# The projection of an attention block started with batch 0 alone, its weights and taps laid out ahead

### What does this kernel compute?

```python
def _gn(v, G=4, eps=1e-05):
    g = v.reshape(B_, G, C_ // G, H_, W_)
    m = jnp.mean(g, axis=(2, 3, 4), keepdims=True)
    s = jnp.var(g, axis=(2, 3, 4), keepdims=True)
    return ((g - m) / jnp.sqrt(s + eps)).reshape(v.shape)

def _mcl(x, Wm, b):                       # one 256x256 matrix for each channel
    return jnp.einsum('bcgw,cfg->bcfw', x, Wm) + b[None, :, :, None]

# _conv(x, w, b, 3): 8 channels to 8, 7 taps along the width
q = _rope(split_heads(_conv(_mcl(x, Wq, bq), q_conv_w, q_conv_b, 3)))
k = _rope(split_heads(_conv(_mcl(x, Wk, bk), k_conv_w, k_conv_b, 3)))
v = split_heads(_conv(_mcl(x, Wv, bv), v_conv_w, v_conv_b, 3))
# softmax(q k^T / sqrt(256)) v, one more projection, then
# x = x + attention(gn(x)); x = x + experts(gn(x))
# x = x + sphere_conv(gn(x)); x = x + sphere_conv(gn(x))
```

### Which lines change?

One block, `front`, takes the place of `load_consts`, `phase_project`, `build_conv_weights` and `load_rope`. The first loads are the weights of channel 0 and then batch 0 of `x`; the statistics of batch 1 are taken between VectorE's bias additions. The channels go in the order 0, 1, 2, 3 of batch 0, then alternately one of batch 1 and one of batch 0, and last 4 to 7 of batch 1; five slots hold the split weights. The projection weights reach the kernel with their contraction axis on the partitions, so no transpose is left; their low part is now made by GpSimd, between the low parts of the rows. Stores have four slots instead of two, PSUM three. The taps come laid out from the host, and taps, constants and rotation table are loaded inside the loop of stores. What only goes (the four old functions, shown above in the kernel) is cut to its heads here.

```diff
-def load_consts(nc, g, eye, own, taps, bt, weights, biases, tab):
...
-def phase_project(nc, x, wqkv, bqkv, zd, eye, t):
+def front(nc, x, wqkv, bqkv, zd, t, T, conv_t, cb, conv_b, consts):
...
+        PER = C // 2
+        LAG = PER
+        order = [(0, c) for c in range(LAG)]
+        for c in range(C):
+            order += [(1, c)] + ([(0, c + LAG)] if c + LAG < C else [])
+        SW, SR, SX, SZ, SP_ = LAG + 1, 2, 2, 4, 3
...
+        X = g.sb("x", [P, B, C, FH, W])
+        Wr = g.sb("wr", [P, SR, FH, 3, H])
+        Wt = [g.sb(f"wt_{k}", [P, SW, FH, 3, H], F32R) for k in ("high", "low")]
...
+        z = g.sb("z", [P, SZ, 3, H])
...
+        pz = g.ps("pz", [P, SP_, 1024])
...
+                def load_weights(c):
+                    if c >= SR:
+                        sp.wait_ge(w_low, c - SR + 1)
+                    for j in range(3):
+                        sp.dma_start(Wr[:, c % SR, :, j], wqkv[j][:, c]).then_inc(w_in[c % SR], 16)
+                def load_x(b, k):
+                    src = x[b, 2 * k:2 * k + 2].rearrange("c (h p) w -> p (c h) w", p=P)
+                    sp.dma_start(X[:, b, 2 * k:2 * k + 2].rearrange("p c h w -> p (c h) w"), src).then_inc(x_in[b][k], 16)
+                def load_bias(half):
+                    for j in range(3):
+                        src = bqkv[j][half * PER:(half + 1) * PER].rearrange("(o c) f -> o (c f)", o=1).partition_broadcast(P)
+                        sp.dma_start(bias[:, j, half * PER:(half + 1) * PER].rearrange("p c f -> p (c f)"), src.rearrange("p o f -> p (o f)"))\
+                          .then_inc(b_in[half], 16)
+                load_weights(0)
+                for k in range(C // 2):
+                    load_x(0, k)
+                load_weights(1)
+                load_bias(0)
+                for k in range(C // 2):
+                    load_x(1, k)
+                load_weights(2)
+                load_weights(3)
+                load_bias(1)
+                for n in range(NB):
+                    if n == 4:
+                        sp.dma_start(T[:, :, :].rearrange("p j x -> p (j x)"), conv_t).then_inc(taps_in, 16)
+                        sp.dma_start(cb[:, :, :].rearrange("p j x -> p (j x)"), conv_b.partition_broadcast(P).rearrange("p o x -> p (o x)")).then_inc(taps_in, 16)
+                    if 6 <= n < 6 + len(consts):
+                        dst, src = consts[n - 6]
+                        sp.dma_start(dst, src).then_inc(consts_in, 16)
+                    if n == 24:
+                        zz = zd.rearrange("b c w j f -> (b c) w (j f)")
+                        sp.wait_ge(set_up, 1)
+                        for lo, hi in ((0, CW_HALO), (CW_HALO + W, ZROWS)):
+                            sp.dma_start(zz[:, lo:hi], zero[:, :].rearrange("p (o f) -> p o f", o=1).broadcast_to([B * C, hi - lo, 3 * H])).then_inc(pad_out, 16)
+                    if n in (8, 12, 16, 20):
+                        load_weights(2 + n // 4)
+                    b, c = order[n // WT]
+                    q = n % WT
+                    sp.wait_ge(z_ready, n + 1)
+                    dst = zd[b, c:c + 1, CW_HALO + q * P:CW_HALO + (q + 1) * P]
+                    sp.dma_start(dst.rearrange("o w j f -> (o w) (j f)"), z[:, n % SZ].rearrange("p j f -> p (j f)")).then_inc(z_out[n % SZ], 16)
+                for s in range(SZ):
+                    sp.wait_ge(z_out[s], NB // SZ * 16)
+                sp.wait_ge(pad_out, 32)
+                sp.wait_ge(consts_in, 16 * len(consts))
...
+                def low_weights(c):
+                    pool.wait_ge(w_high, c + 1)
+                    nc.gpsimd.tensor_tensor(Wt[1][:, c % SW], Wr[:, c % SR], Wt[0][:, c % SW].bitcast(F32), ALU.subtract).then_inc(w_low, 1)
+                def low_rows(k):
+                    pool.wait_ge(x_full, k + 1)
+                    nc.gpsimd.tensor_tensor(xn[1][:, k % SX], xf[:, :], xn[0][:, k % SX].bitcast(F32), ALU.subtract).then_inc(x_low, 1)
+                nc.gpsimd.memset(zero[:, :], 0.0).then_inc(set_up, 1)
+                nc.gpsimd.memset(avg[:, :], 1.0 / P).then_inc(set_up, 1)
+                low_weights(0)
+                low_weights(1)
+                for k in range(len(order)):
+                    low_rows(k)
+                    if k in WHEN:
+                        low_weights(WHEN[k])
+            @block.scalar
+            def _(act):
+                def high_weights(c):
+                    act.wait_ge(w_in[c % SR], (c // SR + 1) * 16 * 3)
+                    if c >= SW:
+                        act.wait_ge(z_done, (place(1, c - SW) + 1) * WT)
+                    nc.scalar.copy(Wt[0][:, c % SW], Wr[:, c % SR]).then_inc(w_high, 1)
+                def root(b):
+                    act.wait_ge(summed[b], 3)
+                    nc.scalar.activation(of("b", b), of("v", b), ACT.Sqrt).then_inc(rooted[b], 1)
+                def normalise(k):
+                    b, c = order[k]
+                    if k >= SX:
+                        act.wait_ge(z_done, (k - SX + 1) * WT)
+                    if k:
+                        act.wait_ge(x_low, k)
+                    col = slice(b * GROUPS + c // CPG, b * GROUPS + c // CPG + 1)
+                    for dst in (xn[0][:, k % SX], xf[:, :]):
+                        ins = nc.scalar.activation(dst, X[:, b, c], ACT.Identity, bias=t["nbias"][:, col], scale=t["rstd"][:, col])
+                    ins.then_inc(x_full, 1)
+                high_weights(0)
+                high_weights(1)
+                root(0)
+                act.wait_ge(normal[0], 1)
+                for k in range(len(order)):
+                    if k == LAG:
+                        root(1)
+                        act.wait_ge(normal[1], 1)
+                    normalise(k)
+                    if k in WHEN:
+                        high_weights(WHEN[k])
+            @block.tensor
+            def _(pe):
+                def average(b, k):
+                    pe.wait_ge(summed[b], k)
+                    nc.tensor.matmul(ps[:, 0:GROUPS], avg[:, :], of("a", b), start=True, stop=True).then_inc(averaged[b], 1)
+                pe.wait_ge(set_up, 2)
+                average(0, 1)
+                average(0, 2)
+                for n in range(NB):
+                    k, q = divmod(n, WT)
+                    b, c = order[k]
+                    if q == 0:
+                        pe.wait_ge(x_low, k + 1)
+                        pe.wait_ge(w_low, c + 1)
+                    if n >= SP_:
+                        pe.wait_ge(z_ready, n - SP_ + 1)
+                    for n0, n1 in ((0, 512), (512, 3 * H)):
+                        for h in range(FH):
+                            for a, v in TERMS:
+                                ins = nc.tensor.matmul(pz[:, n % SP_, n0:n1], xn[a][:, k % SX, h, q * P:(q + 1) * P],
+                                                       Wt[v][:, c % SW, h].rearrange("p j f -> p (j f)")[:, n0:n1],
+                                                       start=(h == 0 and (a, v) == TERMS[0]), stop=(h == FH - 1 and (a, v) == TERMS[-1]))
+                    ins.then_inc(z_done, 1)
+                    if n == STAT_AT + 1:
+                        average(1, 1)
+                    if n == STAT_AT + 2:
+                        average(1, 2)
...
+                def measure(b, c, h):
+                    if c % 2 == 0 and h == 0:
+                        dve.wait_ge(x_in[b][c // 2], 16)
+                    nc.vector.bn_stats(st[:, b, c * FH + h], X[:, b, c, h]).then_inc(bn_done, 1)
+                def first_sum(b):
+                    dve.wait_ge(bn_done, (b + 1) * C * FH)
+                    k = CPG * FH
+                    for q in range(GROUPS):
+                        link(nc.vector.bn_aggr(mv[:, b, q], st[:, b, q * k:(q + 1) * k].rearrange("p k s -> p (k s)")))
+                    link(nc.vector.tensor_copy(of("a", b), mv[:, b, :, 0]))
+                    dve.sem_inc(summed[b], 1)
...
+                for c in range(C):
+                    for h in range(FH):
+                        measure(0, c, h)
+                first_sum(0)
+                second_sum(0)
+                variance(0)
+                scales(0)
+                for n in range(NB):
+                    b, c = order[n // WT]
+                    if n == 0:
+                        dve.wait_ge(b_in[0], 16 * 3)
+                    if c == PER:
+                        dve.wait_ge(b_in[1], 16 * 3)
+                    if n >= SZ:
+                        dve.wait_ge(z_out[n % SZ], n // SZ * 16)
+                    dve.wait_ge(z_done, n + 1)
+                    nc.vector.tensor_tensor(z[:, n % SZ], pz[:, n % SP_, 0:3 * H].rearrange("p (j f) -> p j f", j=3), bias[:, :, c], ALU.add).then_inc(z_ready, 1)
+                    if 1 <= n <= C:
+                        for h in range(FH):
+                            measure(1, n - 1, h)
+                    if n == STAT_AT:
+                        first_sum(1)
+                    if n == STAT_AT + 1:
```

(94 more changed lines are left out.)

174 lines of the change are left out of this document (15 added, 159 removed).

### What does the profiler show before the change?

One profiled execution on the slowest core, in us unless ns is written; L12 is line 12 of the kernel. 1 busy time (PEld: TensorE's weight loads), 2 busy tenths in 40 slices (PEclk: granted clock), 3 DMA queues, 4 the chain that ended last, 5 costly groups with the idle time before them and its releaser, 6 DMA issues. The chain is left out here.

```text
span 2521.6 us, 37031 instructions
## 1 busy us (share of the span) xinstructions
PE 2158.0 (86%) x13484; PEld 1468.0 (58%) x13484; DVE 1413.8 (56%) x2130; ACT 983.6 (39%) x1819; POOL 1013.5 (40%) x684
## 2 busy tenths in 40 slices
PE   1984869999976999987969989989999958995898
PEld 1874754444375444433448768768778745764676
DVE  3443446777535677742434444444454458995995
ACT  1220004555500455542335435445355324532551
POOL 2220034776203476722313323223233236872893
PEclk9997878999987899998979999999999988998899
DMA  5563940111094011107442432332432329745781
GB/s 184 195 207 113 234 133 22 51 39 39 18 233 129 22 51 39 43 18 261 160 170 90 148 121 100 137 138 84 153 138 100 122 64 234 204 120 144 215 227 61
DMA packets 144745, 312.80 MB, mean 124 GB/s; under 512 B 21691, under 2 KB 35771, under 8 KB 136379
## 3 DMA queue, kind: packets, MB, share of 16 engines
q1 hardware_dynamic: 116442, 267.95, 34.5%
q10 hardware_dynamic: 28160, 43.00, 5.3%
HBM read 226.31 MB, written 71.99 MB: 118 GB/s over the span
## 5 line engine op out<-in xcount | busy, mean ns | idle before, releaser
L866 DVE TENSOR_REDUCE at_nm<-at_ps_a 128x1 f32<-128x512 f32 x512 | 326.3, 679 | 178.2 <-PE at_ps_a L720 178.2
L1279 DVE TENSOR_TENSOR ml_f_low<-ml_f,ml_f_high 128x512 fp32r<-128x512 f32 x128 | 177.1, 1384 | 398.3 <-ACT ml_f_high L1254 398.3
L1328 POOL TENSOR_TENSOR ml_ht_low<-ml_hf,ml_ht_high 128x512 fp32r<-128x512 f32 x128 | 166.1, 1298 | 553.9 <-ACT ml_hf L1251 553.9
L810 ACT ACTIVATE at_pt<-at_ps_c 128x512 f32<-128x512 f32 x512 | 278.0, 595 | 231.3 <-PE at_ps_c L737 231.3
L1250 ACT ACTIVATE ml_ht_high<-ml_ps_h,ml_b1t 128x512 fp32r<-128x512 f32 x128 | 88.3, 690 | 385.9 <-PE ml_ps_h L1189 319.2
L1200 PE MATMUL ml_ps_o<-ml_f_high,ml_ht_high 128*128 128x512 f32 x512 | 202.5, 396 | 38.6 <-DVE ml_f_low L1279 29.2
L561 PE MATMUL cv_ps_pc<-at_taps,cv_z 128*128 128x96 f32 x1248 | 155.0, 284 | 64.6 <-DMA cv_z<-z_scratch 63.4
L1189 PE MATMUL ml_ps_h<-ml_xt_high,ml_f_high 128*128 128x512 f32 x512 | 203.1, 397 | 3.4 <-DVE ml_xt_low L1289 3.4
L1200 PE MATMUL ml_ps_o<-ml_f_high,ml_ht_low 128*128 128x512 f32 x512 | 201.0, 393 | 0.0
L1200 PE MATMUL ml_ps_o<-ml_f_low,ml_ht_high 128*128 128x512 f32 x512 | 200.8, 392 | 0.0
L1189 PE MATMUL ml_ps_h<-ml_xt_high,ml_f_low 128*128 128x512 f32 x512 | 200.2, 391 | 0.0
(11 more groups left out here) (220 smaller groups left out, 5380.4 us busy)
## 6 DMA issues: line engine op xcount, KB each, us to landing
ml_f<-in_L_conv_fc_weight SPq DMA_DIRECT2D x64, 1024.0 KB, 4.9
cv_z<-z_scratch SPq DMA_DIRECT2D x104, 384.0 KB, 7.8
z_scratch<-pj_z SPq DMA_DIRECT2D x64, 384.0 KB, 2.3
at_ts<-at_q SPq DMA_DIRECT2D x64, 256.0 KB, 2.5
sa_xw<-x SPq DMA_DIRECT2D x36, 256.0 KB, 5.1
sb_xw<-x SPq DMA_DIRECT2D x36, 256.0 KB, 4.6
pj_x<-in_x SPq DMA_DIRECT2D x4, 2048.0 KB, 16.1
attended<-at_osb SPq DMA_DIRECT2D x32, 256.0 KB, 2.0
```

Of the source, the lines that this page charges most:

```text
L810: nc.scalar.activation(pt[:, t, h], ps_c[:, e % RING], ACT.Exp).then_inc(emptied, 1)
L866: nc.vector.tensor_reduce(nm[:, g % 2, t, h:h + 1], ps_a[:, e % RING], AX_X, ALU.max, negate=True).then_inc(maxed, 1)
L1279: nc.vector.tensor_tensor(f2p[1][:, s % 2], f2[:, s // CH % 2, s % CH], f2p[0][:, s % 2].bitcast(F32), ALU.subtract).then_inc(f2_low, 1)
L1328: nc.gpsimd.tensor_tensor(hT[1][:, s % 2], hf[:, s % 2], hT[0][:, s % 2].bitcast(F32), ALU.subtract).then_inc(h_low, 1)
```

### What were the times without the change?

| what | value |
|---|---|
| device time, median of 3 (range) | 2518.85 us (2517.76 to 2522.64) |
| profiled execution, its own time | 2523.39 us |
| its span | 2521.6 us |
| granted TensorE clock over the span | 0.933 of full |
| busy: TensorE products, VectorE, ScalarE, GpSimd | 2158.0, 1413.8, 983.6, 1013.5 us |
| TensorE busy, 0 to 50 us and 50 to 58.7 us | 1.19 and 2.85 us |
| TensorE busy, 58.7 to 219 us | 146.32 of 160.30 us |
| TensorE busy, 225 to 252 us | 0.00 of 27.00 us |
| DMA share, 58.7 to 219 and 290 to 330 us | 0.59 and 1.04 |

### What happened to the run time?

The kernel now needs 3.1% less time.

The changed kernel takes 2441.69 us (median of 4, 2432.84 to 2449.51), the kernel before in the same comparison 2519.6 us (2517.76 to 2522.64). The ratio is 0.9686 with a 95% interval of 0.9669 to 0.9704: 77.9 us, or 3.1%, faster. The profiled execution took 2440.51 us, its span is 2438.7 us against 2521.6 us.

A forecast was written before the change was run, and what follows sets the result against it. The prediction took a chain of blocks to bound the kernel where the change acts, with TensorE doing nothing useful until 58.67 us. Start 27, projection 20, taps 29 and table 4 sum to 80 us: 2439 us, range 2423 to 2457 us.

The forecast's parts named there:

- Start: Before the first product: without the constants ahead, batch 0 measured by about 20 us, products begin near 32 us, 27 us saved.
- The 2 us put down for loading the first weights ahead of `x`: At the start: standing behind the first weights delays batch 0 by about 2 us, an estimate.
- Projection: Projection's 64 tiles: 134 us plus early waits, about 143 us instead of 164 us, 20 us saved, end near 175 us.
- The tile of 2.10 us: In the projection: a tile takes 0.96 us of addition and 1.14 us of waiting for TensorE; 64 tiles 134 us.
- 8 us of waits on the weights of channels 2 and 4: Early in the projection: two new waits of about 4 us each, weights ahead of rows on ScalarE and GpSimd.
- Taps: From last addition to the convolution's first load: of 33 us about 4 us stays, 29 us saved.
- The rotation table: The table was fetched alone at 345.44 us; removing its block is worth about 4 us more.
- keeps its length: The convolution itself is bound by its DMA, so its duration does not change.
- The later stages stay as they are: The stages behind the changed part were taken as unchanged, with no gain or loss put down for them.
- The rival: Projection: stores, batch 1's loads and weights share DMA engines; a tile takes 3.4 us, eating the 80 us: about 2525 us.

### Why was the prediction right, and where it was off?

The main cause of the 77.9 us is time in which TensorE stood idle behind whole blocks and which the change fills or drops: from the kernel before to the changed one TensorE's idle time fell from 363.6 to 291.1 us, its busy time only from 2158.0 to 2147.6 us. The prediction forecast 80 us (2439 us against 2441.7 measured). Its terms came out less well than their sum. The two profiled executions lie 82.9 us apart, 5 us more than the medians; the terms that it named gave 71.7 us of that, and 11.3 us came from a stretch that it took as unchanged.

- **Start, 27 us predicted, 25.2 measured.** Right: the constants no longer stand ahead and products begin once batch 0 is there. With the statistics of both batches put ahead of the first product, everything else as changed, the first bias addition came at 56.28 instead of 37.46 us and the kernel took 19.3 us more. So beginning with batch 0 alone is the larger part. The 2 us put down for loading the first weights ahead of `x` rested on no row; `x` was asked for 1.5 us behind them. One cost was not foreseen: VectorE's copy of 128x4 stood 3.35 us beside GpSimd's subtraction on the weights of channel 1, 0.17 us when that subtraction was moved. Moving it brought the first addition forward by 3.0 us but the last one by only 0.95, because a load of weights then went out right ahead of the first stores and held them up.
- **Projection, 20 us predicted, 15.8 measured.** The tile of 2.10 us was right: the 63 steps between the additions would be 132.3 us, and 143.26 were taken. (The 143 us forecast count from the first product to the end of the last addition, 164 us before; that took 148.5 us, 3.2 us of the excess because the first tile's products ran 0.43 us apart, at the clock's lower level, as they do in the kernel before.) The prediction put 8 us of waits on the weights of channels 2 and 4. Channel 4's were there: with their split put two turns later the gap of 7.1 us at its place fell to 2.3. Channel 2's cost nothing that the additions show. Instead there were 2.4 us around batch 1's sums on VectorE and 2.4 us around stores that waited behind a load of weights or landed late beside the padding. The reason given for the gain was incomplete: the transposes and the waits for their weights did go (TensorE had waited 12.2 us for weight loads, and one group of transposes took about 1.5 us), but in the changed order that gain is kept only by the deeper slots. With two slots for stores and two in PSUM the projection took 157.37 us, almost the 159.07 of before. Of the 14.1 us that this is more than with four and three, 9.1 fall where a waiting load of weights held up the stores behind it and the padding slowed them; the rest is spread, and the two depths were not tried apart.
- **Taps, 29 us predicted, 28.8 measured**, from the last addition to the convolution's first load. With the blocks of taps and table put back the kernel took 2471.7 us, 30.0 us more (26.4 us more by the kernel before measured beside each), and 33.9 us stood there again. Right.
- **The rotation table, 4 us predicted; 1.9 measured** from the convolution's first load to the attention's. Its block of 4.3 us went, and the convolution, which waits for its loads, took 2.3 us longer from its first product to its last (84.0 against 81.7 us; 79.7 to 84.0 over the profiles of all kernels). The step that the convolution "keeps its length" holds only to within that, and a second profile of the kernel before has 92.4 us for the whole stretch, as the changed kernel: a gain from the table is not shown.
- **"The later stages stay as they are" is the step that failed.** The experts' stage, the second of the four network blocks and not touched, went from 783.2 us (784.3 in a second profile of the kernel before) to 774.8 us (773.9 to 779.2 in five variants of the changed kernel). It was not the clock (TensorE was busy there for 726.2 us before and 727.8 us after, idle for 57.0 and 47.0 us) and not chance. With nothing but the projection's loop on ScalarE written out, the kernel before took 2503.1 us beside 2521.2, and its experts 763.3 us. A change of a program's front end moves every later instruction, and at the two turns of the experts' loop ScalarE's wait was 17.0, 14.3 or 8.5 us long, depending on that, where about 8.1 us is usual between two experts. In the first two cases instructions were fetched by DMA during the loop, in the third none were. The shares fit as well: in the changed kernel TensorE's waits for split weights, which stand behind ScalarE's, fell by 17.3 us, and two new waits of its own at the turns cost 7.0 us. The remaining 2.9 us lie outside this stage, and two profiles of the kernel before differ by 4.3 us over the whole stretch.
- **The rival**, that stores, rows and weights together slow a tile from 2.1 to 3.4 us, did not happen. The DMA engines were 0.96 busy from 0 to 33 us and 0.48 from 120 to 182 us, and in the latter stretch the tiles stood at 2.10 us. Stores did land late in places (up to 9.3 us after issue, beside the padding), which cost 2.4 us and not 80.

So the total was right, and within 3 us of the median by luck: 11.3 us that nobody had forecast stood against 8.3 us missing in the terms that had been. The range of 2423 to 2457 us was wide enough for such a term; the argument wasn't.

### What carries over to other kernels?

When several blocks follow one another, look first for stretches in which the limiting engine does nothing, and price each by the line that ends it; the two large ones came out within 2 us here. When loads and stores are put into one engine's order, price the longest wait in that order in tiles, and let the stores have slots for it (four and three in PSUM were enough here, two and two lost 14.1 us). And compare an untouched stage before and after as well: if it moved, look at the turns of its loops before giving the gain to the change.

### What did the runs show of the hardware?

- **A tiny VectorE operation can last as long as a GpSimd one beside it.** A copy of 128x4 from SBUF to SBUF took 3.35 us against 0.17, and a product of two 128x4 tiles in SBUF took 2.26 us beside a subtraction of 128x1024 on GpSimd (64.64 to 66.90, GpSimd's 64.53 to 66.87 us; 0.16 us elsewhere); additions from PSUM and measurements of 128x512 kept their 0.96 and 0.64 us beside the same subtractions. The Trainium skill, GPSIMD Engine Reference, section 1 (Specifications), says that GpSimd shares its SBUF interfaces with VectorE and contends with its two-port perf modes and with instructions of two SBUF inputs; the product of two SBUF tiles agrees with that, 2.26 us; whether the copy, with one SBUF input, ran in such a mode no run here shows. Its delay was removed by moving GpSimd's work.
- **The turn of a long loop cost ScalarE between 0.4 and 8.9 us, by where the code lies.** At the boundaries between experts where no loop turns it waited 7.7 to 8.4 us in the kernel before. At the turns it waited 17.0 us in both profiles of that kernel, 14.3 in the changed one and 8.5 with four loop bodies written out ahead of it. In the kernel before three packets of instructions were moved around the first turn, between 1480 and 1497 us (ScalarE went on at 1492.60), and ten from 1460 to 1850 us; with the four bodies written out none was. That the turn waits for a fetch of instructions is the reading that fits all of these; why it took 2.7 us less in the changed kernel stays open. The Trainium skill, Runtime: NRT & Kernel Launch, section Instruction fetch mechanics, says that a taken branch to a page outside the two that are held makes the engine wait for a fetch. The two long waits agree with that: they stand at loop turns, move with the code and go with the fetches; the 8.1 us elsewhere are not of this kind. The same section calls the cost of crossing a block boundary mostly hidden; no run here separates that cost.
- **A short idle time of TensorE can be paid twice, or not.** With the weights of channel 4 split later, TensorE stood 1.67 us in line for a small sum, the next products of 512 columns ran 0.43 us apart, at the clock's lower level of 1.2 GHz, and the gap to the next addition was 4.1 us. In the changed kernel it stood 1.65 us at the same place and with two slots for stores 2.20 us, and the next products ran 0.23 us apart, at 2.4 GHz, with a gap of 2.6 us. The length of the wait alone did not decide it.
